# Product with V and down projection of the experts: one f32 product in place of two rounded ones

## The chip, the cores and the metric

The program runs on one core of a Trainium2 chip. The time is the device time of one execution in microseconds (us). Five engines work side by side, each through its own instructions in order: TensorE (PE in the profile, its weight loads are PEld), VectorE (DVE), ScalarE (ACT), GpSimd (POOL) and SyncE (SP), which here only issues DMAs. They wait for one another on semaphores. PE writes into eight PSUM banks (`bank[0]` to `bank[7]`), from which ACT and DVE read.

## The reference, cut to what matters

Two layers run one after the other on `x` of 4 sequences of 512 tokens, 128 wide: a cross-attention layer and a decoder layer (attention with 8 heads over 2 key-value heads, then 8 experts of which each token uses 2). The change lies in the second layer. Weights, keys and values are rounded to 4 bits in groups of 128 (`qgroup`: a whole number times a scale).

```python
def qgroup(w):
    scales = jnp.clip(wmax - wmin, 1e-05, None) / QMAX
    base = jnp.clip(jnp.round(-wmin / scales), 0.0, QMAX)
    wq = (jnp.clip(jnp.round(w2 / scales) + base, 0.0, QMAX) - base) * scales
...
v = qgroup(v)
scores = jnp.einsum('bhqd,bhkd->bhqk', q, k) / np.float32(np.sqrt(HD))
scores = jnp.where(causal[None, None], scores, NEG)
attn = jax.nn.softmax(scores, axis=-1)
o = jnp.einsum('bhqk,bhkd->bhqd', attn, v).transpose(0, 2, 1, 3).reshape(B, S, H * HD)
h = hidden_states + o @ qgroup(w_o).T
...
for e in range(E):
    up = jax.nn.silu(hn @ qgroup(w1[e]).T) * (hn @ qgroup(w3[e]).T)
    moe = moe + rw[:, e:e + 1] * (up @ qgroup(w2[e]).T)
return h + moe.reshape(B, S, D)
```

## The kernel before

The code is written out by hand, engine by engine, in the order in which each engine runs it; semaphores (`wait_ge`, `then_inc`) do the rest. Three stages follow each other: the cross-attention layer with the preparation of the weights, the attention of the decoder layer, and the experts.

**Attention.** The loop `for g in range(G + LAG)` runs over `G` = 32 heads (4 sequences of 8) and two more steps, on every engine. In step g, PE makes the queries of head g+1 (`q_half`, two halves), the scores of head g (`scores`, parts of 256, 512, and 384 with 128 columns, in f32), and for head g-2 the transposes of the probabilities (`probs_T`, L776, three parts) and the product with V (`pv`, L793 and L794). Between them stand pieces for the next sequence (keys and values) and for the last one (output projection `post_H`, router). ACT takes the exponentials (`exps`, L1632), DVE the row maxima (`row_max`, L1197) and the sums' inverse (`inv_sum`, L1205), POOL scales the probabilities (`probs`, L1893) and adds up the rotated queries (`q_sum`, L1887).

For the product with V, each f32 operand is split into a rounded part and the rest. V is kept as whole numbers (`Vint`, which the rounded type `F32R` holds exactly) and its scale goes onto the transposed probabilities: ACT writes `PTh`, the scaled and rounded probabilities (`probsT_hi`, L1646, four instructions a head), DVE writes `PTl`, what the rounding left out (`probsT_lo`, L1215, four a head). PE then multiplies `Vint` by both, key tile by key tile. Of the causal blocks, key tile kt is needed for `S - kt*P` queries; the last one is padded with zeros from 128 to 256 columns. `read_o` (L1655) copies the result out of `bank[7]`.

**Last steps of attention.** In steps 32 and 33 the eight experts' W2 are brought into place: PE transposes (`w2_T`, L810), DVE scales into `w2tmp` (`w2_scale`, L1167), ACT writes the rounded part (`w2_hi`, L1591), POOL the rest (`w2_lo`, L1934). Then PE transposes the first rows (`tile_T(0)`) and waits for all eight `w2_lo` before the first expert product.

**Experts.** Rows sorted by expert are taken in 46 tiles of 128. In step n, PE makes gate and up products of tile n (`gate_up`, L889 to L896), transposes the result of tile n-1 (`up_T`, L527) and makes the down product of tile n-2 (`down`, L909 and L913). ACT takes `silu` (L1726) and the rounded part of the transposed rows (`upT_hi`, L1732); DVE multiplies (`up_rows`, L1440), writes the rest (`upT_lo`, L1446) and adds the two halves of the down product (`moe_row`, L1453); POOL stores the row tile. Pieces of the last sequence (output projection L702, `h_res` L1460, router, sorting) stand between the tiles by number (`POST`).

Of the kernel before, what the change touches and what calls it, by code (L numbers as in the profile page):

```python
# [120 lines left out]
PT_BANKS = ((3, ((0, 0),)), (4, ((1, 0), (3, 3 * P))), (2, ((2, 2 * P),)))  # L121
# [16 lines left out]
def block_kernel(nc, x_in, cst_in, pack_in, rows_in, raw0_in, raw1_in, raw2_in, raw3_in, rope_in, mask_in,  # L138
                 out, rw_dram):
    with ExitStack() as ctx:  # L140
# [94 lines left out]
        Vint = sb(sbk, "v_int", [P, 2, NT, KVH, P], F32R)  # L235
# [6 lines left out]
        PTh = sb(sbk, "probsT_hi", [P, PT_W], F32R)  # L242
        PTl = sb(sbk, "probsT_lo", [P, PT_W], F32R)
# [7 lines left out]
        W2T = sb(ctx, "w2T_hi_lo", [P, E_ * EC * 2 * D], F32R)  # L251
        w2tmp = sb(ctx, "w2_scaled", [P, 2, EC, D])
# [5 lines left out]
        uT_hi = sb(ctx, "upT_hi", [P, 2, EC * P], F32R)  # L258
        uT_lo = sb(ctx, "upT_lo", [P, 2, EC * P], F32R)
# [27 lines left out]
        def raw_span(q, n):  # L287
# [46 lines left out]
        q_mm, qcs_s, q_s, qk_s, rowmax_s, exp_s, rinv_s, probs_s, pt_s, pthi_s, ptlo_s, pv_s, o_s = (sem(n) for n in  # L334
            ("q_done", "q_cos_sin", "q_ready", "scores_done", "rowmax_ready", "exp_done", "inv_sum_ready",
             "probs_ready", "probsT_done", "probsT_hi_ready", "probsT_lo_ready", "pv_done", "oT_ready"))
        ptz_s = sem("probsT_zeros")
# [6 lines left out]
        w2t_s, w2s_s, w2hi_s, w2lo_s = sem("w2T_done"), sem("w2T_scaled"), sem("w2T_hi_ready"), sem("w2T_lo_ready")  # L344
        hTt_s, hThi_s, hTlo_s, gate_s, upmm_s, silu_s, up_s, upT_s, uhi_s, ulo_s, y_mm, y_s, fin_s = (sem(n) for n in
            ("tile_hnT_done", "tile_hnT_hi_ready", "tile_hnT_lo_ready", "gate_done", "up_done", "silu_ready",
             "up_ready", "upT_done", "upT_hi_ready", "upT_lo_ready", "down_done", "moe_row_ready", "final_ready"))
# [176 lines left out]
        def _(pe):  # L524
# [240 lines left out]
            def probs_T(g, part):  # L765
# [6 lines left out]
                if part == 2 and g + LAG >= G:  # L772
                    pe.wait_ge(exp_s, 3 * (G - 1) + 1)
# [6 lines left out]
            def pv(g):  # L780
                b, h = divmod(g, H)
                pe.wait_ge(ptlo_s, 3 * g + 3)
                if h == 0:
                    pe.wait_ge(vint_s, (b + 1) * NT)
                if g == 0:
                    pe.wait_ge(ptz_s, 2)
                if g:
                    pe.wait_ge(o_s, g)
                for kt in range(NT):
                    w = Vint[:, b % 2, kt, h // REP, :]  # L790
                    c = slice(PT_AT[kt], PT_AT[kt] + PT_N[kt])
                    dst = bank[7][:, S - PT_N[kt]:S]
# [111 lines left out]
            def down(i):  # L904
                pe.wait_ge(ulo_s, i + 1)
                for c in range(EC):
                    hi, lo = (a[:, i % 2, c * P:(c + 1) * P] for a in (uT_hi, uT_lo))
                    w = experts[i] * (EC * 2 * D) + c * 2 * D
                    both = lambda first, last: pe.matmul(up_bank(i)[:, 0:2 * D], hi, W2T[:, bass.ds(w, 2 * D)],  # L909
                                                         start=first, stop=last)  # L910
                    if c < EC - 1:
                        both(c == 0, False)
                    pe.matmul(up_bank(i)[:, 0:D], lo, W2T[:, bass.ds(w, D)], start=False, stop=False)  # L913
# [1171 lines left out]
```

## Time and profile before

| | us |
|---|---|
| median of 3 runs | 635.86 |
| lowest, highest | 635.44, 637.86 |
| the profiled execution, whole | 636.99 |
| its span, first to last instruction | 635.2 |
| DVE busy in the span | 502.9 |
| PE busy in the span | 500.7 |
| POOL, ACT busy in the span | 367.8, 328.7 |

The profile is one execution. Its page has the busy time of each engine, the chain of work that ended last, and groups of instructions by line; the trace answers further questions by stretch of time. A matmul's duration has its way through the array in it, which overlaps with the next one: how fast PE goes on is read from start to start. DVE's and ACT's durations overlap a little in the same way.

### The profile page before, as it was taken

The numbers are of one execution on the slowest core, as the hardware profiler recorded it, in microseconds if no ns is written. First come the engines' busy times: TensorE is split into PE (matmuls) and PEld (weight loads), VectorE is DVE, ScalarE is ACT, GpSimd is POOL, SyncE is SP. The second block draws the span as 40 slices with busy tenths as digits, with TensorE's granted clock in tenths as the row PEclk, the third lists the DMA queues.
The fourth block names the chain that finished last, engine by engine and source line by source line (L and its number), as shares of the span: only waits on it lengthen the run. The fifth ranks groups of instructions, "written<-read, shape, count | busy, mean of one in ns | idle before, by whom it ended". The sixth has DMA issues, their size and how long they took to land.

```text
span 635.2 us, 10706 instructions
## 1 busy us (share of the span) xinstructions
PE 500.7 (79%) x3106; PEld 412.1 (65%) x3106; DVE 502.9 (79%) x1367; ACT 328.7 (52%) x773; POOL 367.8 (58%) x604
## 2 busy tenths in 40 slices
PE   2685888941898899888998787988668898499991
PEld 2654856930666578766686555865667777499991
DVE  8989995998889797879988789898534487367772
ACT  1564557134378575665656567565532443245540
POOL 3105759265446974597657887687630767624731
PEclk9976979965799899898998889998878898799996
DMA  8970122000000000000001000010200211214203
GB/s 317 410 293 1 28 90 79 38 1 0 1 2 1 1 1 2 18 1 2 1 11 33 9 2 1 9 35 9 52 18 4 65 46 31 60 43 118 59 25 100
DMA packets 22329, 32.00 MB, mean 50 GB/s; under 512 B 2781, under 2 KB 19169, under 8 KB 21506
## 3 DMA queue, kind: packets, MB, share of 16 engines
q1 hardware_dynamic: 19778, 27.09, 12.4%
q0 software_dynamic: 2496, 4.24, 2.1%
q8 instruction: 27, 0.44, 0.3%
q14 instruction: 28, 0.23, 0.1%
HBM read 15.41 MB, written 15.78 MB: 49 GB/s over the span
## 4 chain that ended last, share of the span: by engine, by line
PE 39%; DVE 29%; POOL 12%; ACT 10%; issue 6%; DMA 2%; SPq 0%; POOLq 0%; DVEq 0%; ACTq 0%
PE bank L758 5%; PE bank L527 4%; PE bank L909 4%; PE bank L693 3%; ACT probsT_hi L1646 3%; ACT probs L1632 3%; DVE neg_max L1197 3%; PE bank L625 2%; DVE bn_parts L944 2%; POOL sorted_rows L1928 2%; POOL probs L1893 2%; PE bank L913 2%; PE bank L889 2%; DVE z_norm_hn_rows L960 1%; PE bank L776 1%
## 5 line engine op out<-in xcount | busy, mean ns | idle before, releaser
L758 PE MATMUL bank<-kT,q_rope 128*128 128x256 f32 (+3 forms) x256 | 101.4, 493 | 12.4 <-ACT probs L1632 11.1
L1893 POOL TENSOR_SCALAR probs<-probs,inv_sum 128x512 f32<-128x512 f32 (+3 forms) x128 | 65.8, 530 | 58.0 <-DVE inv_sum L1205 58.0
L1632 ACT ACTIVATE probs<-bank,neg_max 128x256 f32<-128x256 f32 (+3 forms) x128 | 67.3, 535 | 41.4 <-DVE neg_max L1197 41.3
L1974 POOL DMA_INDIRECT moe_out<-moe_rows,tile_rows x46 | 45.5, 988 | 71.4 <-DVE moe_rows L1453 65.0
L1215 DVE SCALAR_TENSOR_TENSOR probsT_lo<-bank,kv_scale,probsT_hi 128x512 fp32r<-128x512 f32 (+3 forms) x128 | 65.8, 543 | 26.0 <-ACT probsT_hi L1646 25.7
L1646 ACT ACTIVATE probsT_hi<-bank,kv_scale 128x512 fp32r<-128x512 f32 (+3 forms) x128 | 64.6, 536 | 14.8 <-PE bank L776 14.6
L758 PEld LDWEIGHTS bank<-kT,q_rope 128*128 128x128 f32 x256 | 42.6, 205 | 29.7 <-ACT probs L1632 15.8
L1197 DVE TENSOR_REDUCE neg_max<-bank 128x1 f32<-128x256 f32 (+3 forms) x128 | 56.2, 481 | 1.7 <-PE bank L761 1.5
L909 PE MATMUL bank<-w2T_hi_lo,upT_hi 128*128 x184 | 55.2, 352 | 0.4 <-DVE upT_lo L1446 0.2
L776 PE MATMUL bank<-consts,probs 128*128 128x128 f32 x320 | 46.7, 279 | 9.6 <-POOL probs L1893 9.6
L743 PE MATMUL bank<-xnT_hi,wqT_int 128*128 128x256 f32 x128 | 38.2, 319 | 17.0 <-DVE q_sin L1189 16.8
L1887 POOL TENSOR_TENSOR q_rope<-q_cos,q_sin 128x512 f32<-128x512 f32 x32 | 41.0, 1280 | 14.3 <-DVE q_sin L1189 14.1
L1440 DVE SCALAR_TENSOR_TENSOR up<-bank,tile_rows,silu 128x448 f32<-128x448 f32 x46 | 31.4, 682 | 22.5 <-ACT silu L1726 16.7
L1446 DVE TENSOR_TENSOR upT_lo<-bank,upT_hi 128x512 fp32r<-128x512 f32 x46 | 31.7, 690 | 19.7 <-ACT upT_hi L1732 19.6
L1770 POOL TENSOR_TENSOR rstd<-var_eps,minus_half 128x4 f32<-128x4 f32 x20 | 20.5, 1026 | 45.7 <-DVE var_eps L951 45.7
L743 PEld LDWEIGHTS bank<-xnT_hi,wqT_int 128*128 128x128 f32 x128 | 25.2, 197 | 31.7 <-issue 31.6
L776 PEld LDWEIGHTS bank<-consts,probs 128*128 128x128 f32 x320 | 36.0, 144 | 14.5 <-POOL probs L1893 10.7
L793 PE MATMUL bank<-probsT_hi,v_int 128*128 128x256 f32 (+2 forms) x128 | 44.9, 361 | 0.1
L1726 ACT ACTIVATE silu<-bank 128x448 f32<-128x448 f32 x46 | 25.1, 545 | 37.4 <-PE bank L891 37.4
L1732 ACT ACTIVATE upT_hi<-bank 128x512 fp32r<-128x512 f32 x46 | 27.5, 599 | 30.2 <-PE bank L527 30.2
L794 PE MATMUL bank<-probsT_lo,v_int 128*128 128x256 f32 (+2 forms) x128 | 40.3, 336 | 0.0
L1928 POOL DMA_INDIRECT sorted_rows<-z_norm_hn_rows,slot x32 | 32.2, 1005 | 12.0 <-issue 11.4
(279 smaller groups left out, 1504.1 us busy)
## 6 DMA issues: line engine op xcount, KB each, us to landing
sorted_rows<-h_res SPq DMA_DIRECT2D x9, 975.0 KB, 24.7
raw_odd<-in_raw SPq DMA_DIRECT2D x2, 1792.0 KB, 11.0
tile_rows<-sorted_rows SPq DMA_DIRECT2D x46, 65.0 KB, 1.8
moe_tokens<-moe_out SPq DMA_DIRECT2D x8, 256.0 KB, 3.9
raw_even<-in_raw SPq DMA_DIRECT2D x1, 1792.0 KB, 7.3
raw_even<-in_raw SPq DMA_DIRECT2D x1, 1280.0 KB, 10.2
pack<-in_pack SPq DMA_DIRECT2D x1, 1152.0 KB
x_res<-in_x SPq DMA_DIRECT2D x4, 256.0 KB, 3.8
```

Source lines behind the costliest of these rows:

```text
L743: pe.matmul(bank[5][:, k:k + 256], w, xnT_hi[:, b, c], start=True, stop=False)
L758: pe.matmul(bank[bk][:, at:at + w], tok(Qr[:, g % 2, :], qt), kT[:, b % 2, h // REP, 0:w], start=True, stop=False)
L776: ins = pe.transpose(bank[bk][:, at + (qt - kt) * P:at + (qt - kt + 1) * P], block_of(qt, kt), ident)
L793: pe.matmul(dst, w, PTh[:, c], start=(kt == 0), stop=False)
L909: both = lambda first, last: pe.matmul(up_bank(i)[:, 0:2 * D], hi, W2T[:, bass.ds(w, 2 * D)], start=first, stop=last)
L1197: ins = dve.tensor_reduce(nmx[:, g % 4, qt:qt + 1], bank[bk][:, at:at + (qt + 1) * P], AX_X, ALU.max, negate=True)
L1215: ins = dve.scalar_tensor_tensor(PTl[:, c:c + w], bank[bk][:, at:at + w], kvscl[:, v:v + 1], PTh[:, c:c + w].bitcast(F32), ALU.mult, ALU.s ...
L1632: ins = act.activation(EB[:, g % 3, E_AT[qt]:E_AT[qt] + w], bank[bk][:, at:at + w], ACT.Exp, bias=nmx[:, g % 4, qt:qt + 1], accum_out=esum ...
L1646: ins = act.activation(PTh[:, c:c + w], bank[bk][:, at:at + w], ACT.Copy, scale=kvscl[:, v:v + 1])
L1893: ins = pool.tensor_scalar(e, e, rinv[:, g % 4, qt:qt + 1], 1.0, ALU.mult, ALU.mult)
L1928: pool.indirect_dma_start(sorted_rows, bass.IndirectOffsetOnAxis(SLOT[:, b % 2, k, t:t + 1], 0), ZR[:, b % 2, t, k, :], None).then_inc(sen ...
L1974: pool.indirect_dma_start(moe_rows, bass.IndirectOffsetOnAxis(HT[:, i % HT_N, ROW_ID:ROW_ID + 1].bitcast(U32), 0), Y[:, i % Y_N, :], None, ...
```

## The change

For the product with V, POOL (`prep_v`) now writes V with its scale applied, as f32 (`Vq`, two instructions per key tile where there was one). ACT copies the transposed probabilities unscaled and unrounded into one f32 buffer (`PT`), in three instructions a head, one per part of `probs_T`; DVE's `probsT_lo` is gone. PE makes one f32 product for each key tile, of 512, 384, 128 and 256 columns, waiting for the copy of each part by itself. The third part of `probs_T` goes to `bank[3]`, which the first part has used, and so waits for the first part's copy.

For the experts, DVE's `w2_scale` writes W2 in f32 into place; `w2_hi`, `w2_lo` and `w2tmp` are gone. PE waits for W2 in the first `down`, not ahead of the first tile. `down` is four f32 products of 128 columns on one f32 copy `uT`; `upT_lo` is gone, and `moe_row` copies 128 columns where it added up two times 128.

```diff
+PT_BANKS = ((3, ((0, 0),)), (4, ((1, 0), (3, 3 * P))), (3, ((2, 0),)))
...
             def probs_T(g, part):
                 pe.wait_ge(probs_s, g + 1)
                 if g:
-                    pe.wait_ge(ptlo_s, 3 * g)
+                    pe.wait_ge(pts_s, 3 * g)
...
+                if part == 2:
+                    pe.wait_ge(pts_s, 3 * g + 1)
...
-                    pe.matmul(dst, w, PTh[:, c], start=(kt == 0), stop=False)
-                    ins = pe.matmul(dst, w, PTl[:, c], start=False, stop=(kt == NT - 1))
+                for part, (_, kts) in enumerate(PT_BANKS):
+                    pe.wait_ge(pts_s, 3 * g + part + 1)
+                    for kt, _ in kts:
+                        ins = pe.matmul(bank[7][:, kt * P:S], Vq[:, b % 2, kt, h // REP, :],
+                                        PT[:, PT_AT[kt]:PT_AT[kt] + S - kt * P], start=(kt == 0), stop=(kt == 2))
...
             def down(i):
-                pe.wait_ge(ulo_s, i + 1)
+                pe.wait_ge(uT_s, i + 1)
+                if i == 0:
+                    pe.wait_ge(w2s_s, W2_USES)
...
             tile_T(0)
-            pe.wait_ge(w2lo_s, W2_USES)
...
             def w2_scale(n):
                 dve.wait_ge(w2t_s, n + 1)
-                if n >= 2:
-                    dve.wait_ge(w2lo_s, n - 1)
...
             def moe_row(i):
-                dve.tensor_reduce(Y[:, i % Y_N, :], up_bank(i)[:, 0:2 * D].rearrange("p (a d) -> p d a", a=2),
-                                  AX_X, ALU.add).then_inc(y_s, 1)
+                dve.tensor_copy(Y[:, i % Y_N, :], up_bank(i)[:, 0:D]).then_inc(y_s, 1)
...
+            def probsT(g, part):
+                act.activation(PT[:, at:at + w], bank[bk][:, parts[0][1]:parts[0][1] + w], ACT.Copy).then_inc(pts_s, 1)
...
+                for n in range(KVH):
+                    c = i * 2 * KVH + KVH + n
+                    ins = pool.tensor_scalar(Vq[:, b % 2, t, n, :], KVY[:, t, KVH + n, :], -MAGIC, kvscl[:, c:c + 1],
+                                             ALU.add, ALU.mult)
```

On DVE, a step of attention stood before like this, from the queries of the next head to the row maxima:

```order
L1187 SCALAR_TENSOR_TENSOR q_cos<-bank,q_scale,rope 128x256 [waits q_ready,q_done]
L1189 SCALAR_TENSOR_TENSOR q_sin<-bank,q_scale_swapped,rope 128x256
L1215 SCALAR_TENSOR_TENSOR probsT_lo<-bank,kv_scale,probsT_hi 128x512 [waits probsT_hi_ready]
L1215 SCALAR_TENSOR_TENSOR probsT_lo<-bank,kv_scale,probsT_hi 128x384 [waits probsT_hi_ready]
L1215 SCALAR_TENSOR_TENSOR probsT_lo<-bank,kv_scale,probsT_hi 128x128
L1205 RECIPROCAL inv_sum<-exp_sum 128x4 [waits probs_ready,exp_done]
L1215 SCALAR_TENSOR_TENSOR probsT_lo<-bank,kv_scale,probsT_hi 128x256 [waits probsT_hi_ready]
L1197 TENSOR_REDUCE neg_max<-bank 128x1 [waits scores_done] x2
```

And now (L1170 and L1172 are the queries, L1188 the inverse, L1180 the row maxima of the changed file):

```order
L1170 SCALAR_TENSOR_TENSOR q_cos<-bank,q_scale,rope 128x256 [waits q_ready,q_done,vec_own]
L1172 SCALAR_TENSOR_TENSOR q_sin<-bank,q_scale_swapped,rope 128x256
L1188 RECIPROCAL inv_sum<-exp_sum 128x4 [waits probs_ready,exp_done]
L1180 TENSOR_REDUCE neg_max<-bank 128x1 [waits scores_done] x2
L1170 SCALAR_TENSOR_TENSOR q_cos<-bank,q_scale,rope 128x256 [waits q_ready,q_done]
```

The four `probsT_lo` are out of the row, and the row maxima still stand behind the inverse, which waits for the exponentials.

On PE, the product with V at a step's end, and the first wait of the next step, before:

```order
L793 MATMUL bank<-probsT_hi,v_int 128x512 [waits oT_ready,probsT_lo_ready]
L794 MATMUL bank<-probsT_lo,v_int 128x512
L793 MATMUL bank<-probsT_hi,v_int 128x384
L794 MATMUL bank<-probsT_lo,v_int 128x384
L793 MATMUL bank<-probsT_hi,v_int 128x256
L794 MATMUL bank<-probsT_lo,v_int 128x256
L793 MATMUL bank<-probsT_hi,v_int 128x256
L794 MATMUL bank<-probsT_lo,v_int 128x256
L743 MATMUL bank<-xnT_hi,wqT_int 128x256 [waits q_cos_sin,wq_half_repeated,xnT_lo_ready]
```

And now (L736 is the query product of the changed file):

```order
L782 MATMUL bank<-probsT,v_quantised 128x512 [waits probsT_ready,oT_ready]
L782 MATMUL bank<-probsT,v_quantised 128x384 [waits probsT_ready]
L782 MATMUL bank<-probsT,v_quantised 128x128
L782 MATMUL bank<-probsT,v_quantised 128x256 [waits probsT_ready]
L736 MATMUL bank<-xnT_hi,wqT_int 128x256 [waits q_cos_sin,wq_half_repeated,xnT_lo_ready]
```

Eight products have become four, at the same place, and they wait for ACT's copies, no longer for DVE.

On PE again, from the last product with V to the first tile of the experts, before:

```order
L794 MATMUL bank<-probsT_lo,v_int 128x256
L871 MATMUL bank<-consts,tile_rows 128x128 [waits slot_ready,chunk_rows0_loaded]
L871 MATMUL bank<-consts,tile_rows 128x128 x3
L883 TENSOR_LOAD tile_table [waits tile_table_ready,tile_hnT_lo_ready,w2T_lo_ready]
L883 ISA x2
L889 ISA
L889 MATMUL bank<-w1T_hi,tile_hnT_hi 128x448
```

And now (L860, L872 and L878 are these lines of the changed file):

```order
L782 MATMUL bank<-probsT,v_quantised 128x256 [waits probsT_ready]
L860 MATMUL bank<-consts,tile_rows 128x128 [waits slot_ready,chunk_rows0_loaded]
L860 MATMUL bank<-consts,tile_rows 128x128 x3
L872 TENSOR_LOAD tile_table [waits tile_table_ready,tile_hnT_lo_ready]
L872 ISA x2
L878 ISA
L878 MATMUL bank<-w1T_hi,tile_hnT_hi 128x448
```

The wait for W2 (`w2T_lo_ready`) is gone from the first tile's load of its expert's number.

## Rows read from the trace of the kernel before

**Rows 1.** The page, part 1: busy us, share of the span, instructions, by engine

```profile
PE 500.7 (79%) x3106; PEld 412.1 (65%) x3106; DVE 502.9 (79%) x1367; ACT 328.7 (52%) x773; POOL 367.8 (58%) x604
```

**Rows 2.** Stretches: us, busy us of PE, PEld, DVE, ACT, POOL; clock, DMA, GB/s

```profile
165.00:458.00 293.00, 254.57 (x1554) 197.04 (x1553) 250.45 (x675) 185.05 (x517) 204.44 (x360) 0.95 0.03 10
470.00:553.80 83.80, 67.99 (x438) 60.98 (x438) 47.20 (x117) 29.80 (x50) 45.05 (x49) 0.89 0.13 38
553.80:621.50 67.70, 67.34 (x468) 63.16 (x468) 47.83 (x83) 32.91 (x57) 31.11 (x32) 0.96 0.22 59
```

**Rows 3.** The same view for one step of the attention loop

```profile
235.39:242.80 7.41, 7.41 (x46) 5.90 (x44) 5.55 (x14) 5.62 (x16) 5.44 (x11) 1.00 0.00 0
```

**Rows 4.** The chain that ended last, 165 to 458 us: shares by line

```profile
by line: PE bank L758 10.0%; PE bank L693 7.4%; ACT probsT_hi L1646 7.1%; ACT probs L1632 6.9%; issue 5.8%; DVE neg_max L1197 5.6%; POOL probs L1893 4.2%; PE bank L776 3.2%; PE bank L793 2.9%; PE bank L743 2.7%; PE bank L794 2.7%; POOL sort
```

**Rows 5.** That chain in order of time: start, us; first and last of L1215

```profile
186.13 1.52 DVE probsT_lo L1215 x3
...
379.76 0.37 DVE probsT_lo L1215
```

**Rows 6.** Timeline of PE around one product with V: start, us, instruction

```profile
333.03 0.48 PE L793 MATMUL bank<-probsT_hi,v_int 128*128 128x512 f32 x1
...
334.40 0.28 PE L743 MATMUL bank<-xnT_hi,wqT_int 128*128 128x256 f32 x1
```

**Rows 7.** The chain in order of time: f32 products on PE

```profile
251.81 0.86 PE bank L758 x2
...
253.43 0.65 PE bank L758 x2
...
473.74 7.14 PE bank L702 x64
```

**Rows 8.** Groups by line: busy us, mean ns, idle before and its releaser

```profile
L1215 DVE SCALAR_TENSOR_TENSOR probsT_lo<-bank,kv_scale,probsT_hi 128x512 fp32r<-128x512 f32 (+3 forms) x128 | 65.8, 543 | 26.0 <-ACT probsT_hi L1646 25.7
L1446 DVE TENSOR_TENSOR upT_lo<-bank,upT_hi 128x512 fp32r<-128x512 f32 x46 | 31.7, 690 | 19.7 <-ACT upT_hi L1732 19.6
L1646 ACT ACTIVATE probsT_hi<-bank,kv_scale 128x512 fp32r<-128x512 f32 x32 | 21.9, 685 | 14.8 <-PE bank L776 14.6
L1655 ACT ACTIVATE oT<-bank 128x512 f32<-128x512 f32 x32 | 18.9, 591 | 28.5 <-PE bank L794 28.5
L1880 POOL TENSOR_SCALAR v_int<-kv_y 128x256 fp32r<-128x256 f32 x16 | 6.5, 409 | 1.1
```

**Rows 9.** Timeline and chain, 450 to 470 us, and one stretch of it

```profile
450.05 1.30 PE L810 MATMUL bank<-consts,raw_odd 64*128 64x64 f32 x24 [2.36 <-issue]
452.80:455.10 2.30, 2.30 (x10) 2.11 (x8) 0.00 (x0) 0.50 (x1) 2.19 (x6) 0.51 0.24 58
454.66 2.48 POOL w2T_hi_lo L1934 x2
468.09 0.75 DVE L1432 SCALAR_TENSOR_TENSOR tile_hnT_lo<-bank,consts,tile_hnT_hi 128x512 fp32r<-128x512 f32 x1 [1.62 <-ACT tile_hnT_hi L1719]
468.35 1.56 issue
469.91 0.74 PE bank L889
```

**Rows 10.** The chain behind the output projection of the last sequence

```profile
482.60 0.69 DVE h_res L1460
```

**Rows 11.** Stretches of the first tiles, columns as in rows 2

```profile
509.20:520.00 10.80, 9.88 (x64) 7.57 (x63) 10.37 (x42) 4.73 (x10) 6.20 (x7) 1.00 0.19 52
521.20:530.50 9.30, 6.94 (x42) 6.24 (x41) 8.91 (x21) 2.90 (x6) 7.60 (x8) 0.86 0.04 11
```

**Rows 12.** The chain through one down product, 563 us

```profile
563.00 0.12 PE bank L909
...
563.92 0.20 PE bank L889
```

**Rows 13.** The chain behind the last tiles

```profile
618.17 0.57 issue
```

More of the change, by code:

```diff
@@ L241, in block_kernel @@
         rinv = sb(sbk, "inv_sum", [P, 4, NT])
-        PTh = sb(sbk, "probsT_hi", [P, PT_W], F32R)
-        PTl = sb(sbk, "probsT_lo", [P, PT_W], F32R)
+        PT = sb(sbk, "probsT", [P, PT_W])
         sbk.close()
@@ L257, in block_kernel @@
         up = sb(ctx, "up", [P, 2, EC * P])
-        uT_hi = sb(ctx, "upT_hi", [P, 2, EC * P], F32R)
-        uT_lo = sb(ctx, "upT_lo", [P, 2, EC * P], F32R)
+        uT = sb(ctx, "upT", [P, 2, EC * P])
         Y = sb(ctx, "moe_rows", [P, Y_N, D])
@@ L904, in down @@
             def down(i):
-                pe.wait_ge(ulo_s, i + 1)
+                pe.wait_ge(uT_s, i + 1)
+                if i == 0:
+                    pe.wait_ge(w2s_s, W2_USES)
                 for c in range(EC):
[L907 to L913, printed above, removed]
-                    if c == EC - 1:
-                        both(False, True).then_inc(y_mm, 1)
+                    w = experts[i] * (EC * D) + c * D
+                    ins = pe.matmul(up_bank(i)[:, 0:D], uT[:, i % 2, c * P:(c + 1) * P], W2T[:, bass.ds(w, D)],
+                                    start=(c == 0), stop=(c == EC - 1))
+                ins.then_inc(y_mm, 1)
             POST = {1: lambda: post_H_last(B - 1), 5: lambda: post_T4(B - 1),
@@ L1470, in _ @@
                     up_rows(n)
-                if 0 <= n - 1 < MT:
-                    upT_lo(n - 1)
                 if n >= 2:
@@ L1634, in exps @@
                     ins.then_inc(exp_s, 1)
-            def probsT_hi(g, part):
-                b, h = divmod(g, H)
+            def probsT(g, part):
                 if g and part == 0:
@@ L1640, in probsT_hi @@
                 bk, parts = PT_BANKS[part]
+                at, w = PT_SPAN[part]
                 act.wait_ge(pt_s, 3 * g + part + 1)
-                for kt, at in parts:
-                    w = S - kt * P
-                    c = PT_AT[kt] + (P if kt == 3 else 0)
-                    v = (b * NT + kt) * 2 * KVH + KVH + h // REP
-                    ins = act.activation(PTh[:, c:c + w], bank[bk][:, at:at + w], ACT.Copy,
-                                         scale=kvscl[:, v:v + 1])
-                ins.then_inc(pthi_s, 1)
+                act.activation(PT[:, at:at + w], bank[bk][:, parts[0][1]:parts[0][1] + w], ACT.Copy).then_inc(pts_s, 1)
             def read_o(g):
@@ L1681, in _ @@
                     if g >= LAG:
-                        probsT_hi(g - LAG, part)
+                        probsT(g - LAG, part)
                     if part < 2 and 1 <= g <= G:
@@ L1704, in _ @@
                     scale_w2(g - W2_STEP)
-                for n in w2_uses(g):
-                    w2_hi(n)
                 if g >= LAG:
@@ L1966, in _ @@
                         prep_v(b, t)
-            for n in range(W2_USES):
-                w2_lo(n)
             def store_row(i):
```

80 lines of the change are left out of this document (18 added, 62 removed).

## The prediction

> **What bounds the kernel now.** I read the page's busy times first [rows 1]: DVE 502.9 and PE 500.7 of 635.2 us, so no engine carries the whole span, and the question is where each one ends last. The table by stretches [rows 2] splits what the change touches: attention, 165 to 458 us, where PE has 254.6 and DVE 250.5 of 293 us; the first experts' tiles, 470 to 553.8, where PE stands still for 16 of 83.8 us; the later tiles, where PE works 67.3 of 67.7. A single attention step shows how close PE is: in the one at 235 us it is busy all of 7.41 us and DVE 5.55 [rows 3]. The chain of waits in attention [rows 4] is shared out among PE (scores 10.0%, output projection 7.4%), ACT (the rounded probabilities 7.1%, the exponentials 6.9%), DVE (row maxima 5.6%) and POOL. The line that the change takes away whole, DVE's probsT_lo, is hardly in it: eight pieces between 186 and 380 us, of which the first and the last are shown [rows 5], 5.95 us together, though DVE spends 65.8 us on it [rows 8]. Most of that work lies beside other work.
>
> **Part 1, product with V.** Before, eight rounded products take from 333.03 to 334.40, 1.37 us from start to start [rows 6]. The new ones have the form of the scores: an f32 product of 512 columns goes through PE as two instructions in 0.86 us, one of 384 in 0.65 [rows 7]; half of the 512 one is 0.43 for 256 columns; and 64 instructions of the output projection, 32 products of 128 columns, take 7.14 us, 0.223 each. Together 0.86 + 0.65 + 0.43 + 0.22 = 2.16 us, so PE works 0.79 us longer per head. On the path the two old lines have 2.9% and 2.7% of 293 us [rows 4], 16.4 us, which is 12 heads of 1.37. I charge 12 x 0.79 = **+9.5 us**; the ends are 0 and all 32 heads, +25.3.
>
> The Trainium skill (Perfetto Trace Analysis, Engine Utilization) puts a matmul of the f32 kind at half the rate of a rounded one. By that the 1280 columns would cost about 1.08 us and PE would gain 0.29 us per head, -3.5 instead of +9.5 on the path. The scores' rows disagree: 0.86 us for 512 columns is four times 0.215, not twice.
>
> **Part 2, DVE in attention.** Four probsT_lo per head go, and nothing comes. From the chain that is **-5.95 us** [rows 5]. The other end: DVE's absence helps only until PE is full. PE's 254.6 busy us [rows 2] plus 25.3 are 279.9, which leaves at most 13.1 us of the 293 to win.
>
> **Part 3, ACT in attention.** Four scaled copies become three unscaled ones. Of 512 columns, the scaled form takes 685 ns and the unscaled one (the copy of the result) 591 [rows 8], 14% less; one start in four, 25%, goes as well. Between the two I take a fifth of the line's 7.1% of 293, 20.8 us: **-4.2 us**.
>
> **Part 4, new waits and POOL.** The third part of the transposes waits on PE for ACT's first copy. Behind it in PE's queue stand the scores of 512 columns, which wait anyway for exponentials that ACT takes after that copy; so it costs nothing, except in the last two steps, which have no scores, up to one copy (0.59) each. POOL writes V in two instructions per key tile. One of 256 columns takes 409 ns [rows 8]; two of 128 cost between 409 and 818, so 16 times 0 to 0.41 us, 0 to 6.5 us. They stand ahead of POOL's scaling of the probabilities, which has 4.2% of the chain; I take **+1 us**. Attention then changes by 9.5 - 5.95 - 4.2 + 1 = +0.35, which is nothing.
>
> **Part 5, W2 and the first tile.** Before, POOL's w2_lo sits on the chain from 454.66 on, eight times one after another, each behind a scale on DVE and a copy on ACT, and the last product with V and the first tile queue up behind them; the first expert product starts at 469.91, 1.07 us after tile_hnT_lo (468.09 + 0.75) [rows 9]. Now only DVE's scale is left between two transposes. From PE's W2 transposes, 24 in 1.30 us from 450.05 [rows 9], and 8 more with a wait for a scale, I come to 452.0; then the product with V 2.16, ten transposes 10 x 0.112, 32 W2 transposes 32 x 0.054, the last product 2.16, ACT's copy of the result 0.59 and of the rows 0.69, DVE's part 0.75, and the 1.07: 462.2. In the stretch of the product with V at 452.8, however, PE's granted clock was 0.51, the lower level of 1.2 GHz, and it took 2.3 us instead of 1.37 [rows 9]. At that level each new product costs 2.16 more, so both 466.5. The middle, 464.4, gives **-5.5 us** (-3.4 to -7.7).
>
> **Part 6, the tiles.** (a) The output projection ends on PE at 473.74 + 7.14 = 480.88 [rows 7], but DVE adds it up only at 482.60 [rows 10], since upT_lo of tile 0 is ahead of it in DVE's queue and waits for ACT; the next rows' transposes wait for that. It goes: **-1.65**. (b) In two stretches of the first tiles DVE is full, 10.37 of 10.80 and 8.91 of 9.30 us [rows 11]; there are eight upT_lo of 0.69 in them [rows 8]. PE works 16.82 of the 20.1 us, so no more than 3.3 can be won; **-2.5**. (c) In the later tiles PE is the bound. A down product takes 0.92 us before (563.00 to 563.92, [rows 12]); eight instructions of the new form at 7.14/64 = 0.1116 are 0.89. For 25 tiles **-0.75**. (d) Behind the last tiles the chain waits 0.57 us for upT_lo [rows 13]: **-0.6**. What becomes late next in (b) and (c) is PE in both.
>
> **Sum.** +0.35 - 5.5 - 1.65 - 2.5 - 0.75 - 0.6 = -10.65 us. The profiled execution took 636.99 us, 1.8 more than its span; it would take 626.3. It stands 1.1 above the median of the runs, 635.86, so the forecast is **625 us**.
>
> **The rivals.**
>
> *PE takes over (slower).* If PE's longer product is late in every head and what DVE and ACT give up is only turned into waiting for PE, attention costs 25.3 + 1 us, and with the tiles' -11 the sum is +15.3: 651 us. For it: PE is full in steps such as that of rows 3. Against it: PE is idle 38 of 293 us. It decides from 17 heads on the path with nothing handed back (0.79 x 17 + 1 - 11 = +3.4). Chance 0.06.
>
> *Gains cancel.* The product with V late in 20 heads (+15.8), parts 2 to 4 as above (-9.15), W2 at the lower clock (-3.4), nothing in (b), and 1.65 + 0.75 + 0.6 as forecast: +0.25, 636 us. Chance 0.12.
>
> *DVE's relief counts whole.* DVE is the busiest engine [rows 1], and its turn may bound far more steps than one chain shows, since one chain names one path. Then attention gains until PE is full, -13.1, and the sum is -24: 612 us. For it: DVE is at 250.5 of 293, as high as PE. Against it: the eight pieces of rows 5. Chance 0.13. The Trainium skill (Perfetto Trace Analysis, Identifying the Most-Contended Engine) says to relieve the engine with the highest occupancy first, which by itself would lead here; the trace bears it out for 5.95 of 65.8 us only.
>
> *PE's f32 product is cheaper than the scores show.* If it went through PE in half the time of the scores, 1.08 us, part 1 would give -3.5: attention -12.65, sum -23.7, 612 us. Nothing in the rows speaks for it. Chance 0.02.
>
> **How the numbers follow.** The forecast has 0.67; with its own ends (W2 -3.4 to -7.7, (b) 0 to -3.3, POOL up to +6.5, five heads more or fewer on the path) it reaches from 615 to 633. Taking in the two cases at 612 and a little of the cancelling one, the range is 609 to 634. A measurement of this kernel can tell about 0.5%, 3.2 us, from no change. Faster by more than that: forecast, whole relief and cheap product, 0.67 + 0.13 + 0.02 = 0.82. Within it: cancelling, 0.12. Slower: 0.06.
>
> **What would show it.** In the profile of the changed kernel: the f32 product with V 2.16 us from its first start to the next query product at the full clock (part 1; 1.08 for the cheap one); some 32 us less of DVE in the tiles and 66 us less in attention [rows 8], with the length of 165 to 458 within 6 us of 293 (over 300: PE takes over; under 285: whole relief); the copies of 512 columns near 590 ns; the first expert product 3.4 to 7.7 us closer behind the end of the scores; h_res right behind the output projection; 0.89 us per down product in the later tiles. I would be wrong in the mechanism if attention moved by more than 10 us either way, or if the first tile started early and the tiles of the second half did not, because their rows are sent by POOL no sooner.

## The result, and the profile after

The changed kernel takes 621.75 us (median of four runs, 618.48 to 622.16) against 636.86 beside it; the ratio of the runs is 0.9753, 95% interval 0.9711 to 0.9794. The forecast was 625 us, range 609 to 634. The profiled execution took 622.16 us, its span is 620.4, 14.8 shorter than before. Where they went is read from the starts of the same instructions in both traces:

| stretch, us of the profiled execution | before | after | change | forecast |
|---|---|---|---|---|
| first inverse of the sums (head 0) to last (head 31) | 279.73 | 275.92 | -3.8 | +0.35 |
| from there to the first expert product | 19.93 | 16.66 | -3.3 | -5.5 |
| first expert product to tile 21 | 84.79 | 78.10 | -6.7 | -4.15 |
| tile 21 to tile 45 | 61.15 | 60.57 | -0.6 | -0.75 |
| from there to the end | 19.31 | 18.94 | -0.4 | -0.6 |

So the total was right to 4 us, and the first three lines each missed by 2 to 4. That the total came out closer than its parts is luck: attention and the first tiles gave 6.7 us more than forecast, the W2 stage 2.2 less. The page of the changed kernel, part 1, answers to [rows 1]: DVE lost 89.5 us, PE gained 10.2.

```profile
PE 510.9 (82%) x3106; PEld 407.0 (66%) x3106; DVE 413.4 (67%) x1191; ACT 310.9 (50%) x733; POOL 362.5 (58%) x612
```

The stretches, columns as in [rows 2]:

```profile
165.00:446.00 281.00, 261.20 (x1487) 187.83 (x1486) 193.47 (x542) 170.07 (x482) 201.60 (x363) 0.99 0.03 8
446.00:462.70 16.70, 13.33 (x94) 9.69 (x94) 6.69 (x14) 4.80 (x9) 4.20 (x10) 0.80 0.22 52
462.70:540.90 78.20, 64.17 (x443) 58.76 (x443) 32.63 (x97) 29.73 (x50) 45.19 (x49) 0.92 0.14 42
```

In attention PE now works 261 of 281 us, DVE 193. The clock column is the surprise: 0.99, where [rows 2] had 0.95. The page's clock line says where it comes from (40 slices of the span, tenths of full speed; attention is slices 11 to 29). Before:

```profile
PEclk9976979965799899898998889998878898799996
```

After:

```profile
PEclk9977988976699999999999999999889998799996
```

In the trace of before, seven stretches of attention have the lower clock, 1.2 GHz, 23.9 us together; after, one has, 3.4 us. Each of the seven follows a wait of PE of 1.7 to 2.6 us, for DVE's rotated queries, POOL's probabilities or ACT's exponentials. Three more waits of 1.7 to 2.0 us, at 192, 394 and 421 us, are followed by none, so the length of a wait doesn't decide it alone.

The new operations, by line and form (columns as in [rows 8]):

```profile
L1592 ACT ACTIVATE probsT<-bank 128x512 f32<-128x512 f32 x64 | 38.1, 597 | 15.7 <-PE bank L769 15.5 <-issue 0.2
L1592 ACT ACTIVATE probsT<-bank 128x256 f32<-128x256 f32 x32 | 13.0, 407 | 0.1
L1824 POOL TENSOR_SCALAR v_quantised<-kv_y,kv_scale 128x128 f32<-128x128 f32 x32 | 11.6, 375 | 1.2
```

The copies of 512 columns take 597 ns instead of 685, and V on POOL takes 11.6 us instead of the 6.5 of [rows 8]. A chain piece of one product with V (eight instructions, four products) is 2.23 us at the full clock, forecast 2.16:

```profile
440.38 2.23 PE bank L782 x8
```

The Trainium skill (Perfetto Trace Analysis, Engine Utilization) puts a product of the f32 kind at half the full rate, from which the prediction estimated 1.08 us. The measurement decides against that: 2.23 us for 1280 columns.

### The profile page after: what moved, and what is told of

Same layout as the page of the kernel before. It is cut to its first block, busy times and chain, and to the rows that moved or that the text cites. A ratio compares the mean times of both kernels' runs of the same rounds, so it can differ in the third digit from the quotient of the medians.

```text
span 620.4 us, 10493 instructions
## 1 busy us (share of the span) xinstructions
PE 510.9 (82%) x3106; PEld 407.0 (66%) x3106; DVE 413.4 (67%) x1191; ACT 310.9 (50%) x733; POOL 362.5 (58%) x612
## 4 chain that ended last, share of the span: by engine, by line
PE 46%; DVE 26%; POOL 14%; ACT 6%; issue 5%; DMA 2%; SPq 0%; POOLq 0%; DVEq 0%; ACTq 0%
PE bank L782 7%; PE bank L751 6%; PE bank L899 5%; PE bank L520 4%; PE bank L686 4%; PE bank L769 2%; DVE raw_odd L998 2%; ACT probs L1582 2%; DVE bn_parts L929 2%; POOL sorted_rows L1873 2%; POOL probs L1838 2%; ACT probsT L1592 2%; POOL raw_odd L1716 2%; PE bank L736 2%; DVE z_norm_hn_rows L945 2%
## 5 line engine op out<-in xcount | busy, mean ns | idle before, releaser
L751 PE MATMUL bank<-kT,q_rope 128*128 128x256 f32 (+3 forms) x256 | 93.7, 461 | 3.9 <-ACT probs L1582 2.6
L782 PE MATMUL bank<-probsT,v_quantised 128*128 128x512 f32 (+3 forms) x256 | 77.6, 447 | 0.0
L1592 ACT ACTIVATE probsT<-bank 128x512 f32<-128x512 f32 (+1 forms) x96 | 51.1, 533 | 15.8 <-PE bank L769 15.5
L782 PEld LDWEIGHTS bank<-probsT,v_quantised 128*128 128x128 f32 x256 | 42.3, 195 | 25.2 <-issue 16.5
L1180 DVE TENSOR_REDUCE neg_max<-bank 128x1 f32<-128x256 f32 (+3 forms) x128 | 55.9, 477 | 3.1 <-PE bank L754 3.0
L1599 ACT ACTIVATE oT<-bank 128x512 f32<-128x512 f32 x32 | 19.1, 596 | 69.3 <-PE bank L782 69.3
L736 PE MATMUL bank<-xnT_hi,wqT_int 128*128 128x256 f32 x128 | 42.3, 351 | 11.6 <-DVE q_sin L1172 11.6
L899 PE MATMUL bank<-w2T,upT 128*128 x368 | 50.2, 281 | 0.0
L899 PEld LDWEIGHTS bank<-w2T,upT 128*128 128x128 f32 x368 | 46.3, 197 | 0.1
L1188 DVE RECIPROCAL inv_sum<-exp_sum 128x4 f32<-128x4 f32 x32 | 5.6, 176 | 55.6 <-ACT probs L1582 54.5
L1674 ACT ACTIVATE upT<-bank 128x512 f32<-128x512 f32 x46 | 27.5, 598 | 28.9 <-PE bank L520 28.9
L736 PEld LDWEIGHTS bank<-xnT_hi,wqT_int 128*128 128x128 f32 x128 | 25.2, 197 | 24.6 <-issue 23.8
## 6 DMA issues: line engine op xcount, KB each, us to landing
sorted_rows<-h_res SPq DMA_DIRECT2D x9, 975.0 KB, 24.8
```

The lines of the kernel that those rows point to most:

```text
L736: pe.matmul(bank[5][:, k:k + 256], w, xnT_hi[:, b, c], start=True, stop=False)
L751: pe.matmul(bank[bk][:, at:at + w], tok(Qr[:, g % 2, :], qt), kT[:, b % 2, h // REP, 0:w], start=True, stop=False)
L782: ins = pe.matmul(bank[7][:, kt * P:S], Vq[:, b % 2, kt, h // REP, :], PT[:, PT_AT[kt]:PT_AT[kt] + S - kt * P], start=(kt == 0), stop=(kt ...
L899: ins = pe.matmul(up_bank(i)[:, 0:D], uT[:, i % 2, c * P:(c + 1) * P], W2T[:, bass.ds(w, D)], start=(c == 0), stop=(c == EC - 1))
L1180: ins = dve.tensor_reduce(nmx[:, g % 4, qt:qt + 1], bank[bk][:, at:at + (qt + 1) * P], AX_X, ALU.max, negate=True)
L1592: act.activation(PT[:, at:at + w], bank[bk][:, parts[0][1]:parts[0][1] + w], ACT.Copy).then_inc(pts_s, 1)
```

## Experiments

Lengths are of the profiled executions, as in the table; "low" is the time in attention at the lower clock, us; "attention", "W2" and "first tiles" are the first three stretches of the table above; ratios are to the kernel before, beside it. A head's period is the time from its inverse of the sums on DVE to the next head's. These repeat closely: of the 31 of experts_alone, whose attention is the old one, 30 are within 0.1 us of before's. Code outside the edit still moved: the stretch ahead of attention by up to 1.3 us, and the attention of fill_three, which is the changed kernel's, by 1.2.

| | median | ratio (95%) | attention | low | W2 | first tiles |
|---|---|---|---|---|---|---|
| before | | 1 | 279.73 | 23.9 | 19.93 | 84.79 |
| changed | 621.75 | 0.9753 (0.9711 to 0.9794) | 275.92 | 3.4 | 16.66 | 78.10 |
| attention_alone | 633.94 | 0.9950 (0.9930 to 0.9971) | 275.88 | 3.4 | 20.40 | 84.77 |
| experts_alone | 624.76 | 0.9794 (0.9752 to 0.9835) | 278.74 | 20.5 | 17.06 | 78.44 |
| pv_longer | 644.69 | 1.0110 (1.0081 to 1.0140) | 284.60 | 0 | 21.21 | 84.87 |
| lo_gone | 632.07 | 0.9901 (0.9871 to 0.9931) | 277.05 | 27.3 | 19.33 | 84.75 |
| act_short | 633.47 | 0.9928 (0.9901 to 0.9954) | 275.58 | 20.5 | 19.75 | 85.48 |
| clock_fill | 637.34 | 1.0004 (0.9987 to 1.0020) | 278.81 | 6.8 | 20.09 | 85.46 |
| dve_wait_back | 622.54 | 0.9780 (0.9760 to 0.9801) | 276.79 | 3.4 | 16.13 | 78.45 |
| dve_work_back | 641.23 | 1.0063 (1.0034 to 1.0091) | 292.83 | 17.1 | 17.67 | 77.32 |
| dve_bank_work | 630.70 | 0.9889 (0.9852 to 0.9925) | 284.36 | 6.8 | 18.41 | 77.16 |
| dve_lo_back | 655.89 | 1.0290 (1.0265 to 1.0314) | 309.04 | 23.9 | 18.19 | 77.42 |
| short_pv | 608.03 | 0.9553 (0.9530 to 0.9576) | 266.93 | 34.1 | 12.19 | 77.06 |
| fill_three | 617.23 | 0.9664 (0.9638 to 0.9690) | 277.16 | 3.4 | 13.92 | 76.88 |

**The halves.** Each kernel takes one half of the diff and leaves the other lines as before.

> Only the product with V is changed; the experts keep their two rounded products. The two traces put 3.8 us of the 14.8 between the first and the last inverse of the sums (279.73 us before, 275.92 after). If the halves of the change are independent, this gives 633 us, with 1 or 2 stretches at the lower clock in attention instead of 7. If the experts' half is needed for it (the W2 stage, where the f32 product took 4.49 us at the lower clock), what attention wins is lost again there: 635 to 637.

> Only the experts are changed; attention keeps the rounded products and DVE's rest. Independent halves: about 11 us less, 626, with attention at 279.7 us from the first inverse to the last, and 7 stretches at the lower clock in it. If the halves overlap, more than 626.

Both came out as independent halves: -0.5% and -2.1%, together -2.6%, where the whole is -2.5%. The experts bring four fifths. In the attention of experts_alone six of the seven low stretches are left, and the one period that differs from before's, head 29's, is 0.6 us shorter; it is the one whose stretch is missing.

**A longer product alone.**

```diff
+                for kt in (0, 0, 0, 2):
+                    pe.matmul(bank[7][:, S - PT_N[kt]:S], Vint[:, b % 2, kt, h // REP, :],
+                              PTh[:, PT_AT[kt]:PT_AT[kt] + PT_N[kt]], start=True, stop=True)
                 for kt in range(NT):
```

> The kernel before, with 0.8 us of products repeated on TensorE ahead of each head's product with V (three of 512 columns and one of 256, overwritten after): the price of a longer product alone, with nothing taken off DVE or ACT. By the prediction's path theory 12 heads pay, +9.5 us (646), whatever the clock does. By the clock theory the extra work keeps TensorE's clock up, most of the 7 stretches at the lower clock in attention go, and the time grows by less than half of that, 636 to 641.

Attention became 4.9 us longer, half of the forecast's 9.5, and its seven low stretches were gone; the total, 644.7, lies between the two expectations, nearer to the path's. One of the seven, before (stretch, columns as in [rows 2], then two rows of PE's timeline: start, us, instruction, and in brackets the idle time before it and what ended it):

```profile
265.00:268.50 3.50, 3.50 (x15) 2.65 (x14) 3.50 (x10) 0.64 (x3) 2.33 (x5) 0.51 0.03 10
264.67 0.35 PE L743 MATMUL bank<-xnT_hi,wqT_int 128*128 128x256 f32 x1 [1.68 <-DVE q_sin L1189]
...
265.30 1.49 PE L758 MATMUL bank<-kT,q_rope 128*128 128x384 f32 x2
```

The same instructions in pv_longer: PE waits 0.90 us in place of 1.68, has the full clock, and the scores take 0.81 us in place of 1.49.

```profile
268.10:270.10 2.00, 1.95 (x15) 1.61 (x15) 2.00 (x6) 0.00 (x0) 0.47 (x1) 1.00 0.24 72
268.15 0.35 PE L743 MATMUL bank<-xnT_hi,wqT_int 128*128 128x256 f32 x1 [0.90 <-DVE q_sin L1192]
...
268.69 0.81 PE L758 MATMUL bank<-kT,q_rope 128*128 128x384 f32 x2
```

Five of the seven waits became shorter, but two became longer, 2.70 and 3.04 us against 2.33 and 2.55, and no low stretch followed these either. The longer one:

```profile
370.50:373.60 3.10, 2.94 (x15) 1.85 (x16) 1.04 (x3) 2.33 (x6) 3.02 (x6) 1.00 0.00 0
370.52 1.09 PE L776 MATMUL bank<-consts,probs 128*128 128x128 f32 x8 [3.04 <-POOL probs L1896]
```

So the stretches went with the longer product, but not simply because each wait became shorter; what else decides where the clock falls, no run here shows.

Head by head, 14 periods grew by 0.2 to 1.2 us, 9.5 together; 9 shrank, 4.7 together, and 4.1 of these lie in seven heads beside a stretch that before had at the lower clock. So the sum that the path pays came out as forecast (that 14 heads of 0.2 to 1.2 us make just what 12 of 0.79 should have is luck), and about half of it came back beside the stretches that are gone. The whole program lost 1.1%; the W2 stage lost 1.3 us as well.

**The clock alone.**

```diff
+            def fill(g, n):
+                pe.wait_ge(o_s, g - LAG)
+                for _ in range(n):
+                    pe.matmul(bank[7][:, 0:P], ident, ident, start=True, stop=True)
...
+                if g in (6, 22, 23):
+                    fill(g, 7)
...
+                if g == 30:
+                    fill(g, 7)
...
+                if g in (12, 15, 20):
+                    fill(g, 5)
```

> The kernel before, with products whose result nobody reads in seven places of attention alone: where TensorE stood idle for 1.7 to 2.5 us just ahead of one of the seven stretches at the lower clock (steps 6, 22 and 23 ahead of the transposes of the probabilities, 12, 15 and 20 ahead of the second half of the queries, 30 ahead of the scores of 512 columns), 5 or 7 products of 128 columns each, 1.1 to 1.6 us, less than the idle time. No work is taken away from any engine. Clock theory: most of the seven stretches go and attention becomes 4 to 8 us shorter than 279.7. Path theory: the fill is hidden in idle time and changes nothing, 279 to 281 us; if it delays the work behind it, longer.

The expectation was missed: attention is 0.9 us shorter, not 4 to 8, and the total didn't move. The reason is not that the clock is worth nothing. Sums of head periods by group, us, with the number of low stretches behind the stroke (a double one counts as two):

| heads | before | clock_fill | pv_longer | lo_gone | act_short | changed |
|---|---|---|---|---|---|---|
| 0-2 | 25.97/0 | 25.95/0 | 25.74/0 | 23.18/0 | 25.36/0 | 23.44/0 |
| 3-5 | 24.23/1 | 23.91/0 | 23.97/0 | 24.36/1 | 23.96/1 | 23.17/0 |
| 6-8 | 22.36/0 | 22.44/0 | 24.64/0 | 22.42/0 | 21.57/0 | 24.17/0 |
| 9-11 | 31.25/1 | 30.14/0 | 30.96/0 | 31.22/1 | 30.02/0 | 31.05/0 |
| 12-15 | 36.29/1 | 35.66/0 | 36.49/0 | 35.65/1 | 35.61/1 | 34.40/0 |
| 16-19 | 39.06/1 | 37.83/0 | 39.23/0 | 38.63/1 | 37.39/0 | 39.32/0 |
| 20-23 | 38.11/2 | 39.60/1 | 40.16/0 | 37.83/2 | 38.77/2 | 38.17/1 |
| 24-27 | 38.94/0 | 40.66/1 | 40.12/0 | 40.12/1 | 40.25/2 | 38.77/0 |
| 28-30 | 23.54/1 | 22.60/0 | 23.28/0 | 23.64/1 | 22.65/0 | 23.43/0 |

Where a fill took away a stretch and was hidden (heads 3-5, 9-11, 12-15, 16-19, 28-30), the group became 0.3 to 1.2 us shorter, 4.2 in five, some 0.85 each. The periods that shrank most are those of pv_longer, by nearly the same: head 11 by 1.10 us here and 1.05 there, head 19 by 1.22 and 1.15, head 29 by 0.72 and 0.68. Heads 20-23 became longer through a flaw of the fill, which the chain of clock_fill shows: its wait for `bank[7]` to be read came only at 352.04, behind ACT's quantising of keys, and the fill then stood ahead of the transposes.

```profile
351.55 0.49 ACT oT L1666
352.04 0.04 issue
352.09 2.61 PE bank L737 x14
354.70 0.87 PE bank L781 x4
```

Behind it one stretch in heads 24-27 was new. The wait of PE ahead of it is no longer than before, where none followed; before and clock_fill:

```profile
396.06 0.36 PE L743 MATMUL bank<-xnT_hi,wqT_int 128*128 128x256 f32 x1 [2.00 <-DVE q_sin L1189]
393.54 0.36 PE L748 MATMUL bank<-xnT_hi,wqT_int 128*128 128x256 f32 x1 [2.00 <-DVE q_sin L1200]
```

So a stretch taken away was worth something in the five places where that was tried cleanly; the total of this run decides nothing.

**DVE's relief.** Four kernels. lo_gone takes the work out of the kernel before; DVE keeps its waits, and PE waits for ACT in place of DVE:

```diff
-                    ins = dve.scalar_tensor_tensor(PTl[:, c:c + w], bank[bk][:, at:at + w],
...
-                    ins = pe.matmul(dst, w, PTl[:, c], start=False, stop=(kt == NT - 1))
+                    ins = pe.matmul(dst, w, PTh[:, c], start=False, stop=(kt == NT - 1))
```

> The kernel before without probsT_lo on VectorE: VectorE still waits for ACT's copies at those places, TensorE makes the same eight rounded products, the second of each pair on probsT_hi again, so that what rounding left out is left out. DVE's relief alone, at before's length of the product. Prediction's path theory: 5.95 us less in attention (273.8), 13.1 at most (266.6). Theory that the three terms of attention were right and only the product's price was off (pv_longer showed 4.9 us instead of 9.5): the same 5.95. If relief is worth nothing here because DVE is not late, 279.

Attention is 2.7 us shorter, 277.05, less than half of the forecast's 5.95. Heads 0-2 gain 2.8 us, while heads 24-27 lose 1.2, with a low stretch that before didn't have there. By the runs the whole program is 1.0% shorter, 6.3 us (4.4 to 8.2), but that can't be put down to attention: of the 4.6 us that the profiled execution's span is shorter, 0.6 lie in the W2 stage and some 1.3 outside the edit.

The other three put something back into the changed kernel. dve_wait_back: the waits alone, ahead of the inverse (the line shown) and ahead of the row maxima.

```diff
+                if g >= LAG:
+                    dve.wait_ge(pts_s, 3 * (g - LAG) + 2)
```

> The changed kernel, with VectorE waiting for ACT's copies at the places in its queue where probsT_lo stood (the second copy ahead of the inverse, the third ahead of the row maxima), but doing nothing for them. It parts VectorE's relief into work and queue. dve_work_back cost 16.9 us in attention (292.83 against 275.92). If the queue makes it, since the row maxima of a head now wait for a copy that itself waits for bank 3, this run costs 8 us or more of it (attention 284 or longer); if the 66 to 72 us of work make it, under 3 us (276 to 279).

0.9 us in attention, no more than code outside an edit moves, and the interval overlaps with the changed kernel's: the waits alone are worth next to nothing, so the work is what counts. dve_work_back (the first line) and dve_bank_work (the second) put work of the old length at the old place. They differ in one operand; the second also has the first wait of dve_wait_back, and PE waits for DVE before it writes bank 4 again (in the trace no idle time of PE ends with that):

```diff
+                    dve.scalar_tensor_tensor(XTRA[:, kt, 0:w], ROPE[:, 2, 0:w], qscl[:, 0:1], ROPE[:, 3, 0:w],
...
+                    dve.scalar_tensor_tensor(XTRA[:, kt, 0:w], bank[4][:, 0:w], qscl[:, 0:1], ROPE[:, 3, 0:w],
```

> The changed kernel, with VectorE doing work of the length of probsT_lo at its old place in the queue (four instructions a head on constants into a buffer that nobody reads, behind the same copies), while TensorE keeps the f32 product and waits for none of it: DVE's relief alone is undone. Prediction's theory: 6 us slower than the changed kernel (up to 13), 628 us. Clock theory: relief is worth nothing, within 2 us, 622 to 624. Whole-relief rival: 635 or more.

> The changed kernel with VectorE's work back as in dve_work_back, but with its first operand in a TensorE bank (bank 4, released to TensorE a head later), as probsT_lo had it. It tells whether dve_work_back's 16.9 us were VectorE's time or the on-chip buffers that it shared with POOL (its POOL was busy for 215.8 us of attention against 200.3). VectorE's time: 290 us of attention or more. Shared buffers: 280 to 284, what pv_longer and ACT's shorter copies together leave.

With both operands in the on-chip buffers it cost 16.9 us of attention and landed at 641 us, in the range expected for whole relief (635 or more); with one operand in a TensorE bank it cost 8.4, and attention's 284.4 lies just past the range expected for shared buffers, far from the 290 of VectorE's time. DVE's own pieces took 602 ns in the first and 538 in the second, and POOL tells them apart as well. In dve_work_back its scaling of 512 columns and its V are slower (window 170 to 450 us, by line and form):

```profile
L1854 POOL TENSOR_SCALAR probs<-probs,inv_sum 128x512 f32<-128x512 f32 x29 | 23.6, 813 | 48.7 <-DVE inv_sum L1190 48.3 <-PE bank L756 0.3
L1840 POOL TENSOR_SCALAR v_quantised<-kv_y,kv_scale 128x128 f32<-128x128 f32 x32 | 14.5, 464 | 1.2
```

In dve_bank_work they are as in the changed kernel (692 and 375 ns):

```profile
L1858 POOL TENSOR_SCALAR probs<-probs,inv_sum 128x512 f32<-128x512 f32 x31 | 21.3, 688 | 55.6 <-DVE inv_sum L1192 55.5
L1844 POOL TENSOR_SCALAR v_quantised<-kv_y,kv_scale 128x128 f32<-128x128 f32 x29 | 10.5, 372 | 1.2
```

The Trainium skill (Trainium Architecture — The Big Picture, What this means for kernel authors) says that VectorE and GpSimd share a pair of buffer ports under an exclusive lock; 813 against 688 ns agrees. So 8.4 us is the price of DVE's work beside the f32 product, and 16.9 was two things at once; how the 8.5 us between them divide isn't shown. The fourth kernel put `probsT_lo` itself back:

```diff
                 if part == 2:
...
+                    pe.wait_ge(ptlo_s, 3 * g + 1)
...
+                    ins = dve.scalar_tensor_tensor(PTl[:, c:c + w], bank[bk][:, at:at + w], kvscl[:, v:v + 1],
+                                                   PT[:, c:c + w], ALU.mult, ALU.subtract)
```

> The changed kernel, with probsT_lo itself back on VectorE, reading the banks as before and releasing them to TensorE; the product doesn't use its result. dve_work_back, whose operands lay in the on-chip buffers, also stretched POOL's scaling of the probabilities (562 ns against 532), so its price may be too high. Path theory with the measured price of a longer product (attention 284.6 in pv_longer): only ACT's part of the forecast, -4.2, would stand against that, 280 to 285 us of attention; if DVE's relief is worth what dve_work_back says, 290 or more.

309 us of attention, far beyond both expectations. It adds a tie that neither kernel has: since `bank[3]` serves the first and the third part, PE's third transposes, and the scores behind them, wait for DVE's first rest. It doesn't price DVE's work, and I take nothing else from it.

**ACT's part alone.**

```diff
-                for kt, at in parts:
...
-                    ins = act.activation(PTh[:, c:c + w], bank[bk][:, at:at + w], ACT.Copy,
-                                         scale=kvscl[:, v:v + 1])
+                at, w = ((0, 4 * P), (4 * P, 4 * P), (8 * P, 2 * P))[part]
+                act.activation(PTh[:, at:at + w], bank[bk][:, parts[0][1]:parts[0][1] + w], ACT.Copy).then_inc(pthi_s, 1)
```

> The kernel before with ACT's part of the change alone: three unscaled copies a head of 512, 512 and 256 columns in place of four scaled ones; all else is kept, so the scale of V is left out of the product and its last operand is a shifted one. Prediction: 4.2 us less in attention, 275.5. Rival: the wait for ACT is handed to DVE, whose probsT_lo stands behind the copies, and nothing is won, 279 to 280.

4.15 us less in attention, as forecast (by the runs 4.6, 2.9 to 6.3 in the whole). But the table of heads shows that it isn't one price: 3.8 us come from the three groups that lost a low stretch (9-11, 16-19, 28-30), heads 20-27, with two new ones, take 2.0 back, and the other four groups give 2.35.

**A shorter product.**

```diff
-        Vq = sb(sbk, "v_quantised", [P, 2, NT, KVH, P])
+        Vq = sb(sbk, "v_quantised", [P, 2, NT, KVH, P], F32R)
...
-        PT = sb(sbk, "probsT", [P, PT_W])
+        PT = sb(sbk, "probsT", [P, PT_W], F32R)
```

> The changed kernel with the product with V as one rounded product of half the columns' cost of the pair before (the rest that rounding leaves out is left out, and its last product takes 256 columns): some 0.69 us a head instead of 2.2, all else as in the changed kernel. Path theory: 18 heads have the product on the chain after the change, so attention loses 18 x 1.5 = 27 us, 249, and the two products of the W2 stage some 4 more: 591. Clock theory: TensorE becomes idle more often and its clock falls, several stretches at the lower clock come back in attention, and it wins only 12 to 18 us there: 600 to 606.

Only 9.0 us in attention, less than either expectation, with ten low stretches; 608 us in all. Taking 18 heads' pieces off a chain overstated the gain: PE then waits for others (ten waits over 1.3 us in attention, where the changed kernel has three), and the clock falls besides.

**Keeping the clock where PE is on the chain.** In the changed kernel:

```diff
+                if g == G:
+                    fill(6, bank[2][:, 2 * P:3 * P])
                 for n in w2_uses(g):
...
             tile_T(0)
+            fill(11, bank[2][:, 2 * P:3 * P])
...
+                        if n == 21:
+                            pe.wait_ge(silu_s, n - 1)
+                            fill(32, bank[2][:, 0:P])
```

> The changed kernel, with products that nobody reads in three places where TensorE stands still ahead of work that is on the chain: 6 of 128 columns ahead of the W2 transposes of step 32 (1.5 us idle), 11 behind the first rows' transposes (2.6 us idle), 32 ahead of the first rows of the second group (8.2 us idle). If the lower clock is what holds the W2 stage and these tiles back, the W2 stage falls from 16.66 to about 13.3 us (the product that took 4.49 takes 2.2, the transposes 1.7 instead of 2.85), the tiles behind the first gate by 1.5 and the second group's first by 2: 615 us. If it is like clock_fill, where five of seven stretches went and attention became 0.9 us shorter: 621.

The chain of fill_three: the product that took 4.49 us takes 2.37, and the first tile's products 0.20 instead of 0.37.

```profile
449.24 0.68 PE bank L803 x8
449.92 2.37 PE bank L782 x8
...
458.94 2.46 PE bank L789 x22
461.40 0.14 issue
461.54 0.46 PE bank L884
462.00 0.20 PE bank L885
```

The W2 stage falls to 13.92 us, the first tiles by 1.2; in the second group the lower clock came all the same, at 538.9, though for 3.4 us in place of 10.2, and some 0.5 us were won. At 617 us it lies between the two expectations, 615 and 621. The interval, 0.9638 to 0.9690, lies below the changed kernel's, and no other kernel here that computes the whole is as fast.

## Why the prediction was right, and where it was not

**Part 1 (product with V).** The duration was right (2.23 against 2.16) and so was the sum on the path (9.5 us in 14 heads of pv_longer, against 9.5 in 12). The step that failed is that it was charged at an unchanged clock: the term of +9.5 measured +4.9. The forecast looked at granted clocks in the W2 stage and nowhere in attention, though seven stretches at 0.5 stood there. In pv_longer all seven went; in the changed kernel PE has three waits over 1.3 us in attention where it had ten, and one low stretch. How much of the changed kernel's -3.8 us is the clock isn't shown, since no run gives it the stretches back and nothing else.

**Parts 2 and 3 (DVE, ACT).** ACT's -4.2 was measured as -4.15, partly by luck: 1.8 us of it is the balance of the heads whose low stretches went and came. DVE's -5.95 was too much for lo_gone (2.7 us, its absence from attention before, one execution) and too little for dve_bank_work (8.4, its return beside the f32 product). So the chain gave a price of the right order and no better, and the rival of whole relief, -13.1, is out: though DVE was the busiest engine, 66 us of its work were worth 3 to 8.

**Part 4 (POOL and waits).** V costs POOL 5.1 us more, near the upper end of 0 to 6.5; how much of it is on the path wasn't tried alone, nor was the wait for `bank[3]`. The terms that were measured alone, 4.9 - 4.15 - 2.7 to 8.4, leave -2.0 to -7.7 for a whole of -3.8; they don't add up to better than that, since each moves the others' waits and the clock.

**Part 5 (W2).** -3.3, just beyond the end of -3.4 to -7.7. The middle, -5.5, has one of the two products at the lower clock in it, and one did run so (4.49 us), so the miss of 2.2 lies elsewhere. The chain of the changed kernel:

```profile
446.17 2.85 PE bank L799 x32
449.02 4.49 PE bank L782 x8
...
453.53 0.45 ACT oT L1599
...
454.02 0.61 ACT probsT L1592
...
454.76 0.41 PE bank L769 x2
...
455.85 0.70 DVE w2T L1150
...
457.37 2.37 PE bank L782 x8
```

and the clock of that stretch:

```profile
446.40:453.20 6.80, 6.80 (x40) 4.88 (x38) 3.02 (x6) 0.00 (x0) 4.17 (x10) 0.50 0.24 53
```

The first 32 W2 transposes are at 0.50 too: 2.85 us, where 450.05 to 452.0, 1.95, was charged. And between the two products stand 3.86 us instead of the 2.85 of ten and 32 transposes: the third part waits for ACT, which first copies the result out (0.45 and 0.61), and the last W2 for DVE (0.70). Part 4 named the wait of the third part and its price for the last steps; the sum of part 5 then left it out. The two together are 1.9 of the 2.2 us. fill_three bears out the clock's part: with the clock up, the stage is 2.7 us shorter than in the changed kernel, 6.0 shorter than before. Two slips of the prediction change nothing: its terms add up to 462.27 and not 462.2, and the chain of before holds five of the eight w2_lo, not all.

**Part 6 (tiles).** (a) was right: `h_res` starts 0.08 us behind the output projection, 1.7 before, and the first two tiles take 12.8 us instead of 14.4.

```profile
466.23 7.55 PE bank L695 x64
473.86 0.70 DVE h_res L1416
...
475.58 0.47 PE bank L878
476.05 0.20 PE bank L879
...
477.30 0.89 PE bank L899 x8
```

(b) was right too: from tile 9 to tile 16, which holds both DVE-full stretches, 24.8 us became 22.2. What was missed is, by the trace, again the clock: before, stretches at 0.5 lay at 483.5 and 497.2, behind waits of PE of 2.1 us each. The first of these waits went with (a), the second is 1.7 now; both stretches are gone, and tile 2 to 3 takes 2.4 us instead of 3.7, tile 6 to 7 3.6 instead of 4.1. That is 1.9 of the 2.5 us; experts_alone shows the same two times, but no run parts the clock from the shorter waits here. (c) and (d) were right: 0.89 us for a down product, and 0.6 and 0.4 us.

**The rivals.** PE taking over needed attention to grow by 7 us; it is 3.8 shorter. The cheap product is out (2.23 us). Gains cancel was right on one point, the lower clock in the W2 stage. The forecast's own check, attention within 6 us of 293, held by the measure of the table (3.8 shorter).

## What to carry to other kernels

Price an edit from the chain, but ask as well where the granted clock stands below full before the edit, and whether the edit changes the waits of PE ahead of those places: in pv_longer that was worth 4 to 5 us, as much as most terms of the sum. Which wait the clock will fall behind can't be told from its length alone, so try it. A chain's share is a first price for a line that is taken away (5.95 us forecast for DVE, 2.7 to 8.4 measured), and an engine's busy time is none. To price an engine's work by putting work in, read the same kind of memory as the original, or another engine pays.

## What was not expected of the hardware

More work on TensorE can cost half of its price on the path: 9.5 us in pv_longer came to 4.9, with seven stretches at 1.2 GHz gone. A stretch was worth 0.3 to 1.2 us in attention, where other engines are often the late ones, and 17 products that nobody reads won 2.7 us in the W2 stage, where PE is the late one. The length of a wait doesn't settle whether the clock falls behind it: one of 1.68 us was followed by 1.2 GHz in the kernel before, one of 3.04 us in pv_longer was not. The Trainium skill (TensorE: Matmul & The Clock Gate, Why this matters for your kernels) asks to keep TensorE continuously busy; fill_three agrees, with its 2.7 us. DVE work on two buffer operands made POOL's scaling of 512 columns 125 ns longer; the same work on a TensorE bank didn't.
